# Quantised feed-forward with rows normalised on ScalarE and inner rows padded to 128; local queries of a routed attention padded to 128 rows

### What does this kernel compute?

```python
# routed attention: 8 heads of 64, windows of 64 tokens, and 256 selected tokens
q, k, v = split(layernorm(x) @ wqkv_l, 3)
sim = einsum('bhnid,bhnjd->bhnij', qw * scale, kk)        # kk: own window and both neighbours
sim = where(valid, sim, neg); attn = softmax(sim)
light_out = (attn @ vv) @ wo_l
hq, hk, hv = rms(x[iq]) @ wq_h, rms(x[ikv]) @ wkv_h       # selected tokens, 256 each
heavy_out[iq] = (softmax(hq * scale @ hk.T) @ hv) @ wo_h

# quantised feed-forward, twice: x = x + ffn(layernorm(x)), inner width 704
def fp4_quant_dequant(x):                                 # blocks of 16 along the last dim
    scale = maximum(max(abs(xb)) / 6, 1e-12)
    return GRID[searchsorted(MID, abs(xb / scale))] * sign(xb) * scale
gate, up = fp4_linear(x, w_gate), fp4_linear(x, w_up)
return fp4_linear(silu(gate) * up, w_down)
```

### What does the change do?

The local and selected queries of each head stand in a tile of 128 rows whose other 64 rows are zero, so their scores matmuls take all 128 rows of the keys of both heads. In the feed-forward, ScalarE normalises the rows as x * rstd + shift, one tile further ahead, with shift computed once per stage; the last inner block is padded with zero rows; and the stage that stores the output computes no row statistics.

```diff
--- before.py
+++ after.py
@@ -1184,9 +1184,9 @@
         xl, hn, (hn_hi, hn_lo) = sb("xl", [P, NT, C]), core.xn, pair("hn", [P, NT, C])
         raw = core.xnT
         xT = pair("xT", [P, KC, LB_TP])
-        q, k = sb("q", [P, 2, T]), sb("k", [P, 2, LB_TP])
+        q, k = sb("q", [P, 2, 2, T]), sb("k", [P, 2, LB_TP])
         v, hv = sb("v", [P, 2, LB_KT, LB_I // 2]), sb("hv", [P, 2, LB_ST, LB_I // 2])
-        hqk = sb("hqk", [P, 2, 2, LB_SEL])
+        hq, hk = sb("hq", [P, 2, 2, LB_SEL]), sb("hk", [P, 2, LB_SEL])
         oh, back = sb("oh", [P, NT, LB_SEL], F32R), sb("back", [P, LB_ST, T], F32R)
         gT = sb("gT", [P, 2, KC, LB_SEL])
         nmx, sums, rr = sb("nmx", [P, RING, 2]), sb("sums", [P, RING, 2]), sb("rr", [P, RING, 2])
@@ -1232,7 +1232,7 @@
             def _(pe):
                 def scores(n):
                     b, m, kind, i, par = of(n)
-                    r0, c = LB_D * par, (LB_FC * b + m) % 2
+                    c = (LB_FC * b + m) % 2
                     bank = ps[:, S_BANK + n % 2, :]
                     if n >= 2:
                         pe.wait_ge(s_e, n - 1)
@@ -1246,11 +1246,11 @@
                         part = bank[:, 2 * P * t:2 * P * t + 2 * P]
                         qt = 2 * i + t
                         if kind == "light":
-                            mine = q[r0:r0 + LB_D, c, qt * P:qt * P + P]
-                            keys = k[r0:r0 + LB_D, c, qt * P:qt * P + 2 * P]
+                            mine = q[:, c, par, qt * P:qt * P + P]
+                            keys = k[:, c, qt * P:qt * P + 2 * P]
                         else:
-                            mine = hqk[r0:r0 + LB_D, c, 0, t * P:t * P + P]
-                            keys = hqk[r0:r0 + LB_D, c, 1, :]
+                            mine = hq[:, c, par, t * P:t * P + P]
+                            keys = hk[:, c, :]
                         last = nc.tensor.matmul(part, mine, keys, start=(kind == "heavy"), stop=(kind == "heavy" or t == 1))
                     last.then_inc(s_s, 1)
 
@@ -1443,14 +1443,18 @@
                     if kind in ("q", "k"):
                         if chunk >= 2:
                             act.wait_ge(s_s, 6 * (chunk - 2) + 4)
-                        dst = q[:, chunk % 2, :] if kind == "q" else k[:, chunk % 2, LB_W:LB_W + T]
-                        nc.scalar.copy(dst, bank).then_inc(s_qk, 1)
+                        if kind == "q":
+                            nc.scalar.copy(q[0:LB_D, chunk % 2, 0, :], bank[0:LB_D, :])
+                            nc.scalar.copy(q[LB_D:P, chunk % 2, 1, :], bank[LB_D:P, :]).then_inc(s_qk, 1)
+                        else:
+                            nc.scalar.copy(k[:, chunk % 2, LB_W:LB_W + T], bank).then_inc(s_qk, 1)
                         act.drain().then_inc(free, 1)
                     if kind == "hqk":
                         if chunk >= 2:
                             act.wait_ge(s_s, 6 * (chunk - 2) + 6)
-                        nc.scalar.copy(hqk[:, chunk % 2, :, :],
-                                       bank.rearrange("p (r n) -> p r n", r=2)).then_inc(s_hqk, 1)
+                        nc.scalar.copy(hq[0:LB_D, chunk % 2, 0, :], bank[0:LB_D, 0:LB_SEL])
+                        nc.scalar.copy(hq[LB_D:P, chunk % 2, 1, :], bank[LB_D:P, 0:LB_SEL])
+                        nc.scalar.copy(hk[:, chunk % 2, :], bank[:, LB_SEL:2 * LB_SEL]).then_inc(s_hqk, 1)
                         act.drain().then_inc(free, 1)
                     if kind == "v":
                         half, t0 = i // 3, 2 * (i % 3)
@@ -1583,6 +1587,9 @@
                 for x in xT:
                     for c0 in (0, LB_W + T):
                         nc.vector.tensor_copy(x[:, :, c0:c0 + LB_W], bcast(junk[:, 0:LB_W], 1, 2))
+                for x in (q, hq):
+                    nc.vector.memset(x[LB_D:P, :, 0, :], 0.0)
+                    nc.vector.memset(x[0:LB_D, :, 1, :], 0.0)
                 for c0 in (0, LB_W + T):
                     nc.vector.memset(k[:, :, c0:c0 + LB_W], 0.0)
                 nc.vector.tensor_copy(identb[:, :], core.ident[:, :])
@@ -1972,7 +1979,6 @@
 
     nc = core.nc
     blocks = lambda a: a.rearrange("p n (k e) -> p (n k) e", e=F4_BLK)
-    dve.drain()
     nc.vector.tensor_reduce(sc, blocks(x), op=ALU.max, axis=AX.X, apply_absolute_value=True)
     dve.drain()
     nc.vector.tensor_scalar(sc, sc, 1.0 / 6.0, 1e-12, ALU.mult, ALU.max)
@@ -2015,6 +2021,7 @@
             def _(dve):
                 dve.wait_ge(core.loaded["f4"], core.loads["f4"])
                 for key, _ in kinds:
+                    dve.drain()
                     x = w[key][:, :, :]
                     m, width = x.shape[1], x.shape[2]
                     size = m * width
@@ -2096,18 +2103,19 @@
         v, m = sb("v", [P, 1, W]), sb("m", [P, 1, W])
         sg = sb("sg", [P, 2, F4_I])
         hT = sb("hT", [P, 2, F4_IC, P])
-
-        s_std, s_q, s_xTp, s_xT, s_gu, s_sg, s_h, s_hTp, s_hT, s_y, s_res = (
-            sem(x) for x in ("std", "q", "xTp", "xT", "gu", "sg", "h", "hTp", "hT", "y", "res"))
+        shift = sb("shift", [P, TILES, 1])
+
+        s_std, s_q, s_xTp, s_xT, s_gu, s_sg, s_h, s_hTp, s_hT, s_y, s_res, s_shift, s_xn = (
+            sem(x) for x in ("std", "q", "xTp", "xT", "gu", "sg", "h", "hTp", "hT", "y", "res", "shift", "xn"))
 
         def every_tile(eng, step):
 
             for k in range(2):
                 step(k, k)
-            with eng.Fori(1, TILES // 2 - 1) as i:
+            with eng.Fori(1, TILES // 2 - 2) as i:
                 for k in range(2):
                     step(i * 2 + k, k)
-            for t in (TILES - 2, TILES - 1):
+            for t in range(TILES - 4, TILES):
                 step(t, t % 2)
 
         def there(t, d):
@@ -2166,8 +2174,7 @@
                     if not first(t):
                         pe.wait_ge(s_res, t)
                     for m in range(F4_IC):
-                        size = min(P, F4_I - m * P)
-                        last = nc.tensor.matmul(ps[:, 7, 0:C], hT[0:size, k, m, :], w["f4_dT"][0:size, m, :],
+                        last = nc.tensor.matmul(ps[:, 7, 0:C], hT[:, k, m, :], w["f4_dT"][:, m, :],
                                                 start=(m == 0), stop=(m == F4_IC - 1))
                     last.then_inc(s_y, 1)
 
@@ -2179,6 +2186,12 @@
             @block.scalar
             def _(act):
                 std_of_tokens(core, act, s_std)
+
+                def normalised(t, k):
+                    if not (isinstance(t, int) and t < 2):
+                        act.wait_ge(s_xTp, t - 1)
+                    nc.scalar.activation(xn[:, k, :], res[:, t, :], ACT.Identity, bias=shift[:, t, :],
+                                         scale=rstd[:, t, :]).then_inc(s_xn, 1)
 
                 def copy_x(t, k):
                     act.wait_ge(s_xTp, t + 1)
@@ -2196,21 +2209,27 @@
                     nc.scalar.copy(hT[:, k, 0:4, :], ps[:, 5, :].rearrange("p (m q) -> p m q", m=4))
                     nc.scalar.copy(hT[:, k, 4, :], ps[:, 6, 0:P])
                     nc.scalar.copy(hT[0:64, k, 5, :], ps[0:64, 6, P:2 * P]).then_inc(s_hT, 1)
+                    if there(t, 3):
+                        normalised(t + 3, 1 - k)
                     if there(t, 2):
                         copy_x(t + 2, k)
 
+                act.wait_ge(s_shift, 1)
+                normalised(0, 0)
+                normalised(1, 1)
                 copy_x(0, 0)
                 silu(0, 0)
+                normalised(2, 0)
                 copy_x(1, 1)
                 every_tile(act, step)
 
             @block.vector
             def _(dve):
+                nc.vector.memset(hT[64:P, :, F4_IC - 1, :], 0.0)
+                nc.vector.memset(w["f4_dT"][64:P, F4_IC - 1, :], 0.0)
                 rstd_of_tokens(core, dve, s_std)
-
-                def normalised(t, k):
-                    nc.vector.tensor_scalar(xn[:, k, :], res[:, t, :], mv[:, t, 0:1], rstd[:, t, :],
-                                            ALU.subtract, ALU.mult)
+                nc.vector.scalar_tensor_tensor(shift[:, :, :], mv[:, :, 0:1], -1.0, rstd[:, :, :],
+                                               ALU.mult, ALU.mult).then_inc(s_shift, 1)
 
                 def rounded(k, lo, hi):
                     blocks = slice(lo // F4_BLK, hi // F4_BLK)
@@ -2228,6 +2247,8 @@
                 def finish(t):
                     dve.wait_ge(s_y, t + 1)
                     nc.vector.tensor_tensor(res[:, t, :], ps[:, 7, 0:C], res[:, t, :], ALU.add).then_inc(s_res, 1)
+                    if store:
+                        return
                     dve.drain()
                     nc.vector.bn_stats(core.stats[:, 0, :], res[:, t, :])
                     dve.drain()
@@ -2236,9 +2257,9 @@
                     nc.vector.tensor_copy(mv[:, t, :], core.mv1[:, 0, :])
 
                 def step(t, k):
+                    dve.drain()
                     if there(t, 2):
-                        dve.wait_ge(s_xTp, t + 1)
```

(5 more changed lines are left out.)

### What did one profiled run look like?

How to read it: one execution, slowest core, us unless ns; L and a number is a source line. 1 busy time by engine, 2 the same in 40 slices (tenths; PEclk the granted TensorE clock), 3 DMA queues, 4 the chain that set the end, 5 groups by cost and what they waited for, 6 DMA issues and landing times. The chain is left out here.

```text
span 4894.8 us, 59730 instructions
## 1 busy us (share of the span) xinstructions
PE 3919.6 (80%) x19240; PEld 2599.4 (53%) x19240; DVE 2934.8 (60%) x5538; ACT 1749.0 (36%) x3490; POOL 1554.0 (32%) x1463
## 2 busy tenths in 40 slices
PE   2888877994599999987993677774887788888888
PEld 2555556883477777766883334342554233333555
DVE  4566656664544445456664556556897466664898
ACT  2555543441344443443441232322111255545111
POOL 2555525445555444435445000000000433430000
PEclk7898988997799999988997788887998699998999
DMA  4988902553100000002554100000000544440000
GB/s 123 262 215 240 260 24 84 163 170 114 34 1 1 1 1 1 1 28 89 165 165 141 32 0 0 0 0 13 0 0 1 108 88 94 92 91 14 9 13 13
DMA packets 222619, 348.69 MB, mean 71 GB/s; under 512 B 34136, under 2 KB 127258, under 8 KB 216218
## 3 DMA queue, kind: packets, MB, share of 16 engines
q1 hardware_dynamic: 199706, 261.27, 17.7%
q0 software_dynamic: 22656, 84.24, 7.9%
HBM read 166.90 MB, written 169.87 MB: 69 GB/s over the span
## 5 line engine op out<-in xcount | busy, mean ns | idle before, releaser
L2532 DVE TENSOR_REDUCE ab_nmx<-banks 128x1 f32<-128x512 f32 x512 | 334.9, 687 | 226.8 <-PE banks L2348 226.0
L2586 POOL DMA_DIRECT2D ab_kT<-in_ab_ones x4 | 2.1, 535 | 1072.6 <-POOLq L2737 1072.6
L1620 POOL TENSOR_TENSOR lb_pq<-lb_pq,lb_rr 128x512 f32<-128x512 f32 x192 | 201.6, 1053 | 424.1 <-DVE lb_rr L1519 421.5
L2474 ACT ACTIVATE ab_pt<-banks 128x512 f32<-128x512 f32 x512 | 273.8, 600 | 94.8 <-PE banks L2358 83.0
L1514 DVE TENSOR_REDUCE lb_nmx<-banks 128x2 f32<-128x512 f32 x192 | 132.1, 688 | 278.1 <-PE banks L1254 277.1
L1402 ACT ACTIVATE lb_pq<-banks,lb_nmx 128x256 f32<-128x256 f32 x384 | 178.9, 471 | 301.0 <-DVE lb_nmx L1514 300.9
L2358 PE MATMUL banks<-ab_qT,ab_kT 49*128 49x512 f32 x512 | 232.1, 501 | 56.5 <-ACT ab_pt L2474 51.7
L2348 PE MATMUL banks<-ab_kT,ab_qT 48*128 48x512 f32 x512 | 239.6, 517 | 30.3 <-DMA ab_kT<-ab_spill 19.2
L2358 PEld LDWEIGHTS banks<-ab_qT,ab_kT 49*128 49x128 f32 x512 | 94.1, 198 | 271.9 <-ACT ab_pt L2474 158.7
L279 PE MATMUL banks<-da_pt,da_vx 128*64 128x512 f32 (+3 forms) x1024 | 183.5, 508 | 0.0
L346 ACT ACTIVATE da_pt<-banks 128x512 f32<-128x512 f32 (+1 forms) x384 | 174.9, 535 | 13.7 <-PE banks L264 12.6
(11 more groups left out here) (534 smaller groups left out, 11347.9 us busy)
## 6 DMA issues: line engine op xcount, KB each, us to landing
moe_xs<-zero SPq DMA_DIRECT2D x71, 512.0 KB, 11.0
moe_ys<-zero SPq DMA_DIRECT2D x71, 512.0 KB, 11.8
moe_a_w_raw<-in_moe_w SPq DMA_DIRECT2D x48, 512.0 KB, 3.7
moe_b_w_raw<-in_moe_w SPq DMA_DIRECT2D x48, 512.0 KB, 3.7
da_spill<-da_hi SPq DMA_DIRECT2D x128, 128.0 KB, 2.4
ab_spill<-ab_hi SPq DMA_DIRECT2D x128, 128.0 KB, 2.4
da_qT<-da_spill POOLq DMA_DIRECT2D x32, 384.0 KB, 6.9
da_kT<-da_spill POOLq DMA_DIRECT2D x32, 384.0 KB, 10.6
```

The lines of the kernel that those rows point to most:

```text
L1620: nc.gpsimd.tensor_tensor(pq[:, n % RING, :, :], pq[:, n % RING, :, :], bcast(rr[:, n % RING, :], 2, 2 * P), ALU.mult).then_inc(s_p, 1)
L2474: nc.scalar.activation(pt[:, s % RING, :], ps[:, EXP_BANK + s % 3, :], ACT.Exp, scale=AB_D ** -0.5).then_inc(s_e, 1)
L2532: nc.vector.tensor_reduce(nmx[:, g % 2, col:col + 1], ps[:, MAX_BANK + n % 3, :], op=ALU.max, axis=AX.X, negate=True).then_inc(s_mx, 1)
```

### How fast was the old version?

| | us |
|---|---|
| median of three runs | 4904.13 |
| profiled execution | 4896.55 |
| its span | 4894.8 |
| TensorE busy in the span | 3919.6 (80%) |
| VectorE busy | 2934.8 (60%) |
| ScalarE busy | 1749.0 (36%) |
| local scores matmuls (L1254), 512 records | 0.402 each in the mean |
| last feed-forward, bn_stats / bn_aggr / copy (L2232, L2234, L2236) | 0.429 / 0.182 / 0.169 |
| last feed-forward, normalisation (L2212) | 0.409 |
| last feed-forward, an operation over 960 columns (L1976, L1982, L1988) | 1.135 to 1.141 |

### What was expected?

TensorE was taken to bound the routed attention, VectorE both feed-forwards. The terms gave 4904 - 42 - 22 + 3 = 4843 us, put at 4846 for weight loads possibly left exposed; range 4818 to 4882.

### Did it help?

Change in run time: -1.5%.

The changed kernel takes 4827.97 us (median of four runs, 4817.64 to 4831.58) against 4903.94 us before, in a comparison on the same chips: ratio 0.9847, 95% interval 0.9835 to 0.9858, 76 us less. The forecast was 4846 us. Its profiled execution, at 4831.58 us, is the slowest of the four, and that of the kernel before, at 4896.55 us, is faster than all of its timed runs, so the two spans differ by only 65.4 us (4894.8 and 4829.4).

The account below looks back on a forecast made before the run.

Parts of the forecast that it names:

- The cause named: Routed attention: TensorE sets the pace; 64-row scores between 128-row work expose weight loads; 32 to 64 us, likeliest 42.
- The term that was mis-sized: Routed attention: 0.1 to 0.2 us at each of two changes in 128 local slots, one in 64 selected; likeliest 42 us.
- The 3 us kept back for a bf16 mask: Routed attention: some weight loads may stay exposed because the mask is bf16; forecast 4846 us instead of 4843.
- Clearing the padding: Routed attention: clearing the padding of the scores' queries adds about 3 us.
- The feed-forwards: Both quantised feed-forwards: VectorE loses the normalisation; 0.31 us saved per tile, 0.38 in the last stage; 22 us together.
- Two steps: Feed-forwards: reduction starts 0.97 us after the product; in the last, ScalarE's normalisation runs 4711.18 to 4711.65, reduction not before 4711.70.
- The path to a slower kernel: Routed attention: fuller rows draw granted clock from 1.00 towards 0.89, adding some 90 us to 800, near 4930; slower 0.03.

### Why was the prediction right, and which of its terms were off?

**The main cause.** The forecast was 58 us less, 42 of them from the routed attention; 76 us were measured. The cause named was right: TensorE sets the pace of the routed attention, and scores matmuls on 64 rows between work on 128 rows leave weight loads uncovered. With only the scores padded, and the feed-forwards as before, the kernel took 4833.03 us, against 4904.83 before and 4827.97 with the whole change. With half of the scores matmuls put back on 64 rows, at the same number of changes of the row count as before, the routed stretch (from its first to its last maximum) went back from 749.2 us to 811.1 us (810.8 before). So the price is paid at each change between 64 and 128 rows, and padding with zeros removes the changes while each matmul streams the same 256 columns. By the Trainium skill (TensorEngine Tiling (Array Packing), Key Properties), "Changing tiling mode (not just tile) drains the TensorE"; the traces agree: with half of the scores on 64 rows, TensorE's weight loads stood idle for 0.33 us at each of a slot's two changes, and with 128 rows throughout the turn's load started at 1657.64, under scores that ran to 1658.02.

**The term that was mis-sized.** The prediction put 0.1 to 0.2 us on each of two changes in 128 local slots, and on one change in 64 selected slots: 42 us as the likeliest. The size of one change was in that range, 0.17 us in the mean, but the likeliest figure took less (42 us over 320 changes are 0.13 us each), and a selected slot has two changes as well: before, its scores stood 0.33 us behind a 128-row projection and 1.06 us ahead of the 128-row turn. In both kinds of slot the three steps from the work ahead of the scores to the work behind the turn became 0.34 us shorter (0.09, 0.19 and 0.06 us), over 192 slots 66 us. The stretch gave 61.6 us; TensorE's busy time fell from 99.58 to 98.92 us in 100, an estimated 5 us over the stretch, which is about the rest. The 3 us kept back for a bf16 mask that might leave its neighbour's load exposed were not needed: the scores start 0.22 us behind the mask instead of 0.33, about what its columns take.

**Clearing the padding.** The forecast was 3 us more, and it held. From the stage's reciprocal (1252.14 us before, 1253.19 us after) to the first routed maximum (1296.93 and 1301.31 us), 44.8 us became 48.1 us, 3.3 us more; the four fills lie in between, from 1255.09 to 1258.4 us. The other 1.1 us of the 4.4 us by which the stretch began later stood ahead of them.

**The feed-forwards.** Forecast 22 us, 0.31 us per tile in the first and 0.38 in the last. Measured from a tile's maximum reduction to the next, 11.10 us became 10.91 and 10.90: 0.19 and 0.20 per tile, 13 us in the traces. Two steps failed. In the first stage the prediction let the reduction start 0.97 us behind the product; it took 1.05 us there even with ScalarE long done, so VectorE alone holds it. That is 0.08 of the 0.12 us per tile that were missed; the other 0.04 us were not traced. In the last it rightly said that ScalarE's normalisation behind its copies would hold the tile and hide the statistics, but gave the normalisation 0.47 us and named no row for it. In the routed attention the exponential, an activation over 128x256 values out of a bank, takes 0.47 us; the normalisation takes 0.61 us, 0.14 of the 0.18 us missed per tile. With it moved ahead of ScalarE's wait, a tile of the last stage fell to 9.97 us and the kernel to 4807.26 us, while the first stage stayed. With the statistics computed again, a tile took 10.96 us and the kernel 4831.71 us. So dropping them bought 0.06 us per tile of the 0.95 they cost.

**What the prediction left out.** It put nothing on the stages that the change doesn't touch. The two experts stages took 1160 us together before, 1158 us with only the scores padded, and 1166 to 1172 us in the four kernels with the new feed-forward. In the changed kernel's trace that is about all of what the new feed-forward gained in its own stages, and leaving the new feed-forward out cost only 5 us.

So part of the closeness of 4846 us to 4827.97 us is luck: in the traces the routed attention gave 20 us more than forecast, the feed-forwards 9 us less, and the experts stages took back 12 us, for which there was no term.

**The path to a slower kernel** was a lower granted clock under fuller rows. It stayed at 1.00 through the routed attention. Its price was also summed too low: 800 us at 0.89 of the speed take 99 us more, not 90.

**What stays open.** Why the experts stages are longer with the new feed-forward. In the second of them the transfers that bring its weights were issued over 460.3 us, 453.8 before, 453.0 with the padded scores alone, and 456.9 to 458.1 in the three other kernels that hold the new feed-forward. No experiment looked at it. Of the feed-forward's parts, padding the down projection was not tried alone either: before, 0.33 us of idle stood in the weight loads on each side of its 64-row block too, and it is gone. The medians (76 us) and the two spans (65.4 us) differ by 11 us; the traced run of the changed kernel was 4 us above its median, and that of the kernel before 7 us below.

### What carries over to other kernels?

Where TensorE is the limit, look for narrow matmuls between full ones and for a constant idle in the weight loads with the releaser "issue": count the changes of row count rather than the narrow matmuls, since padding half of them can return nothing. Count both sides of every narrow group, and look at changes of the column count too: the matmuls by the values, on 64 columns, still have 0.17 us of such idle on each side, and what that costs was not tried. When work is moved to an idle engine, its place in that engine's order mattered more here than its length: put it before the wait, not behind the copies that the critical path needs. Taking work from an engine that then waits for another buys next to nothing, until the other's work is moved too. And compare the stages that a change doesn't touch: here the experts stages took back most of what the new feed-forward gained, for a cause that stays open.

### What did the runs show of the hardware?

- A change from 128 to 64 rows and the change back cost 0.34 us of TensorE's time together. They cost as much within one group of scores (0.33 us between weight loads) as between two kinds of matmul, and the same idle time stood in the feed-forward's down projection (0.33 us on each side). Between weights of 128 and of 64 columns the weight loads stood idle for 0.17 us. Between full-height matmuls of bf16 and float32 there was no such gap: the scores start 0.22 us behind the mask.
- Zero rows cost no time on TensorE: four records on 64 rows span 1.13 us with the exposed load, four on 128 rows 1.03 us, both with the granted clock at 1.00.
- A ScalarE activation with bias and scale per partition over 128x256 float32 values in SBUF took 0.58 to 0.61 us, where a copy of the same shape out of a bank took 0.35 to 0.38 us.
